# Five split pairs in place of three in layer two of a recommendation tower, with lows made by adding DMAs

**Profile.** How to read it: one execution, slowest core, us unless ns; L and a number is a source line. 1 busy time by engine, 2 the same in 40 slices (tenths; PEclk the granted TensorE clock), 3 DMA queues, 4 the chain that set the end, 5 groups by cost and what they waited for, 6 DMA issues and landing times.

```text
span 2190.0 us, 23317 instructions
## 1 busy us (share of the span) xinstructions
PE 2152.5 (98%) x6108; PEld 1156.5 (53%) x6108; DVE 1998.5 (91%) x974; ACT 1169.3 (53%) x4623; POOL 609.7 (28%) x418
## 2 busy tenths in 40 slices
PE   4999999999999999999999999999999999999998
PEld 1555555555555555555555555555555555555553
DVE  3999999999999999999999999999999999999982
ACT  1555555555655645645645645645645645645643
POOL 5565655655655655655000000000000000000000
PEclk9999999999999999999999999999999999999999
DMA  7766767766766767766656656656656656656630
GB/s 227 179 166 168 178 168 169 177 169 169 176 169 170 175 170 170 174 171 170 156 151 148 154 152 148 154 152 148 152 152 151 152 153 150 152 151 152 151 70 0
DMA packets 105725, 342.98 MB, mean 157 GB/s; under 512 B 19457, under 2 KB 19841, under 8 KB 105586
## 3 DMA queue, kind: packets, MB, share of 16 engines
q1 hardware_dynamic: 92562, 322.24, 59.6%
q0 software_dynamic: 13152, 20.60, 3.7%
HBM read 195.97 MB, written 12.59 MB: 95 GB/s over the span
## 4 chain that ended last, share of the span: by engine, by line
PE 96%; DMA 1%; ACT 1%; DVE 1%; POOL 0%; SPq 0%; issue 0%; ACTq 0%
PE ps L523 50%; PE ps L515 24%; PE ps L489 20%; PE ps L498 1%; PE ps L580 1%; DVE z L350 1%; ACT ps L404 0%; DMA x_arr<-x 0%; POOL gathered L264 0%; DMA rot<-field_rows 0%; DVE z_low L336 0%; PE ps L585 0%; PE ps L574 0%; PE ps L575 0%; DMA gathered<-in_table,row_no 0%
## 5 line engine op out<-in xcount | busy, mean ns | idle before, releaser
L350 DVE TENSOR_TENSOR z<-x_arr,rot 128x2048 f32<-128x2048 f32 x512 | 1154.3, 2286 | 115.2 <-PE ps L523 103.9
L523 PE MATMUL ps<-z,w_sb 128*128 128x512 f32 x2560 | 1143.4, 594 | 7.3 <-DVE z L350 7.2
L404 ACT ACTIVATE ps<-ps,b_sb 128x64 f32<-128x64 f32 x2048 | 597.9, 319 | 347.1 <-PE ps L515 347.0
L523 PEld LDWEIGHTS ps<-z,w_sb 128*128 128x128 f32 x2560 | 487.2, 190 | 547.4 <-issue 521.1
L404 ACT ACTIVATION_READ_ACCUMULATOR ps<-ps,b_sb 128x1 f32 x2048 | 492.2, 240 | 0.0
L264 POOL DMA_INDIRECT gathered<-in_table,row_no x256 | 449.8, 1757 | 104.1 <-issue 102.9
L436 ACT ACTIVATE z_high<-z 128x2048 fp32r<-128x2048 f32 x192 | 367.2, 1913 | 192.9 <-DVE z L350 192.7
L489 PE MATMUL ps<-z,w_sb 128*128 128x512 f32 x1024 | 460.4, 593 | 3.9 <-DVE z L322 3.9
L336 DVE TENSOR_TENSOR z_low<-z,z_high 128x2048 fp32r<-128x2048 f32 x192 | 438.9, 2286 | 6.3 <-ACT z_high L436 6.3
L515 PE MATMUL ps<-z_high,w_high 128*128 128x512 f32 x768 | 318.5, 495 | 0.0
L489 PEld LDWEIGHTS ps<-z,w_sb 128*128 128x128 f32 x1024 | 194.6, 190 | 224.7 <-issue 213.7
(11 more groups left out here) (32 smaller groups left out, 293.7 us busy)
## 6 DMA issues: line engine op xcount, KB each, us to landing
rot<-field_rows SPq DMA_DIRECT2D x256, 512.0 KB, 5.9
x_arr<-x SPq DMA_DIRECT2D x128, 512.0 KB, 7.7
x_arr<-x SPq DMA_DIRECT2D x256, 256.0 KB, 6.0
fields<-field_rows SPq DMA_DIRECT2D x63, 512.0 KB, 3.9
fields<-field_rows SPq DMA_DIRECT2D x63, 256.0 KB, 4.3
field_rows<-gathered POOLq DMA_DIRECT2D x62, 128.0 KB, 4.7
gathered<-in_table,row_no POOLq DMA_INDIRECT x256, 5.6
field_rows<-gathered POOLq DMA_DIRECT2D x62, 64.0 KB, 5.1
```

What stands on the lines that cost most here:

```text
L350: dve.tensor_tensor(z2[:, p % 4, :, :], x1_arr[:, k, 2 * ARR[p]:2 * ARR[p] + 2, :], rot[:, k, TILE[p]:TILE[p] + 1, :].to_broadcast([P, 2, N]),
L404: last = act.activation(ps[rows, half, at:at + D], ps[rows, half, at:at + D], ACT.Relu, bias=bias[rows, :], accum_out=sums[rows, e:e + 1])
L523: last = pe.matmul(ps[:, half, :], w2_sb[:, 2 * FULL.index(p) + a, :], z2[:, p % 4, a, half * HALF:(half + 1) * HALF], start=(begin and a ...
```

**Starting point.**

| what | before |
|---|---|
| median of 3 runs | 2191.86 us (2189.69 to 2193.44) |
| profiled execution: time / span | 2191.64 us / 2190.0 us |
| TensorE busy | 2152.5 us, 98% |
| VectorE busy | 1998.5 us, 91% |
| ScalarE busy | 1169.3 us, 53% |
| GpSimd busy | 609.7 us, 28% |
| chain that ended last | TensorE 96% (L523 50%, L515 24%, L489 20%) |
| DMA | 342.98 MB, mean 157 GB/s; the 16 engines 0.62 to 0.68 busy in the loop |

**Reference program.**

```python
# B=1024 examples, 32 tables, rows of 64 floats; e is (1024, 32, 64), fp32
def cin_layer(h, h0, W, b):                  # every pair of fields, element by element
    Wr = W.reshape(128, h.shape[1], 32)
    return relu(einsum('bhd,bmd,ohm->bod', h, h0, Wr) + b[None, :, None])
x1 = cin_layer(e, e, W1, b1)                 # layer one: 128 channels
x2 = cin_layer(x1[:, :64], e, W2, b2)        # layer two: 64 x 32 products, 128 channels
z  = concat([x1[:, 64:], x2], axis=1).sum(-1)
h  = relu(concat([z, dense_ctx], 1) @ W_top1 + b_top1)
y  = relu(h @ W_top2 + b_top2) @ W_top3
```

**Change tried.** Pairs 3, 5 and 7 are split as before (high by ScalarE, low by VectorE). Pairs 0 and 1 are split in a new way: ScalarE writes minus the rounded product into `zs`; TensorE multiplies that by minus the weights and by minus the weights' low part (`pair2_minus`, eight fp32r products per pair); then a DMA of GpSimd adds the product tile to `zs` in place, which leaves the low part, and TensorE multiplies that by the high weights (four products) near the end of the chunk. The leftover of layer one gets its low part in the same way, in place of `low16` on VectorE. Six product tiles `z` are shared by both layers, where there were two of layer one and four of layer two. The top layers' weights are loaded at the end, into `rot`. GpSimd's gathers are cut in halves, between which it issues the additions.

```diff
-SPLIT = (2, 4, 6)
-PE_ORDER = (0, 1, 3, 2, 5, 4, 7, 6)
+SUMMED = (0, 1)
+SPLIT = (3, 5, 7)
+PE_ORDER = (2, 3, 4, 5, 6, 0, 1, 7)
+SLOT1 = (2, 3)
+SLOT2 = (0, 1, 4, 5, 2, 3, 5, 4)
...
@@ gpsimd
+            def gate(i, n):
+                dst = bass.AP(tensor=gates.tensor, offset=i * (8 * 16) + n * 16, ap=[[16, 1], [1, 16]])
+                pool.dma_start(dst, ids_sb[0:1, 0:16]).then_inc(gate_passed, 16)
+            def add_leftover(i, k):
+                pool.wait_ge(z5_minus_ready, 2 * i + k + 1)
+                gate(i, 3 * (k % 2))
+                pool.dma_start(z5_parts[64:128, :].bitcast(F32), z5, accum_op=ALU.add).then_inc(z5_low_here, 16)
+            def add_products(i, k):
+                for d, p in enumerate(SUMMED):
+                    pool.wait_ge(minus_used, ND * (2 * i + k) + d + 1)
+                    gate(i, 3 * (k % 2) + d + 1)
+                    pool.dma_start(zs[:, d, :, :].bitcast(F32), z[:, SLOT2[p], :, :],
+                                   accum_op=ALU.add).then_inc(summed_here[d], 16)
...
+            with pool.Fori(0, GROUPS - 2) as i:
+                add_leftover(i, 1)
+                add_products(i, 0)
+                pool.wait_ge(stored, 16 * STORES * (i + 1))
+                pool.wait_ge(row_ready, 2 * i + 5)
+                row_numbers(i + 2, 1)
+                gathers(0)
+                pool.wait_ge(rows_here, 16 * (JG * (i + 2) + JG // 2))
+                pool.wait_ge(row_ready, 2 * i + 6)
+                add_leftover(i, 2)
+                add_products(i, 1)
+                row_numbers(i + 3, 0)
+                gathers(1)
+                store_group(i + 2)
...
@@ vector
             def phase(i, k):
+                products2(i, k, 0)
+                if exists(i, k, 1):
+                    low(i, k - 1, 2)
                 products16(i, k + 1)
                 products1(i, k + 1, 0)
-                products2(i, k, 0)
                 products2(i, k, 1)
                 products1(i, k + 1, 1)
-                low16(i, k + 1)
-                for p in range(2, PAIRS2):
-                    products2(i, k, p)
+                products2(i, k, 2)
+                products2(i, k, 3)
+                products2(i, k, 4)
+                low(i, k, 0)
+                products2(i, k, 5)
+                products2(i, k, 6)
+                low(i, k, 1)
+                products2(i, k, 7)
...
@@ scalar
+            def minus(i, k, d):
+                p = SUMMED[d]
+                act.wait_ge(z2_ready, PAIRS2 * (2 * i + k) + p + 1)
+                if exists(i, k, 1):
+                    act.wait_ge(mm2_done, PAIRS2 * (2 * i + k - 1) + PE_DONE[p])
+                act.activation(zs[:, d, :, :], z[:, SLOT2[p], :, :], ACT.Copy, scale=-1.0).then_inc(minus_ready, 1)
             def phase(i, k):
+                minus(i, k, 0)
                 high16(i, k + 1)
                 if exists(i, k, 1):
                     sum2(i, k - 1)
+                minus(i, k, 1)
                 high(i, k, 0)
                 relu1(i, k + 1)
+                sum1_begin(i, k + 1)
                 high(i, k, 1)
-                sum1(i, k + 1)
+                sum1_end(i, k + 1)
                 high(i, k, 2)
...
@@ tensor
+            def pair2_minus(i, k, d):
+                if d == 0 and exists(i, k, 2):
+                    pe.wait_ge(sum2_done, 2 * i + k - 1)
+                pe.wait_ge(minus_ready, ND * (2 * i + k) + d + 1)
+                w = slice(2 * d, 2 * d + 2)
+                parts(i, k, [(w2_minus[:, w, :], zs[:, d, :, :]), (w2_low[:, w, :], zs[:, d, :, :])],
+                      begin=(d == 0)).then_inc(minus_used, 1)
...
             def phase(i, k):
                 pair1(i, k + 1, 0)
-                pair2(i, k, PE_ORDER[0])
+                for d in range(ND):
+                    pair2_minus(i, k, d)
                 pair1(i, k + 1, 1)
                 apart16(i, k + 1)
-                for p in PE_ORDER[1:]:
+                for p in PE_ORDER:
                     pair2(i, k, p)
```

More of the change, by code:

```diff
@@ L40 @@
 ARR = (0, 0, 1, 1, 0, 1, 0, 1)
-SPLIT = (2, 4, 6)
-PE_ORDER = (0, 1, 3, 2, 5, 4, 7, 6)
-FULL = tuple(p for p in range(PAIRS2) if p not in SPLIT)
-NS = len(SPLIT)
+SUMMED = (0, 1)
+SPLIT = (3, 5, 7)
+PE_ORDER = (2, 3, 4, 5, 6, 0, 1, 7)
+PARTED = SUMMED + SPLIT
+FULL = tuple(p for p in range(PAIRS2) if p not in PARTED)
+NS, ND = len(SPLIT), len(SUMMED)
 SLOTS = 2
@@ L87, in build @@
         x1_arr = sb("x1_arr", [P, 2, 4, N])
-        z1 = sb("z1", [P, 2, 2, N])
-        z5 = sb("z5", [64, N])
+        z = sb("z", [P, 6, 2, N])
+        leftover = sb("leftover", [P, N])
+        z5, apart = leftover[0:64, :], leftover[64:128, :]
         z5_parts = sb("z5_parts", [P, N], F32R)
-        z2 = sb("z2", [P, 4, 2, N])
         z2_high = sb("z2_high", [P, SLOTS, 2, N], F32R)
         z2_low = sb("z2_low", [P, SLOTS, 2, N], F32R)
+        zs = sb("zs", [P, ND, 2, N], F32R)
         sums1 = sb("sums1", [P, EX])
@@ L99, in build @@
         w2_sb = sb("w2_sb", [P, 2 * len(FULL), O])
-        w2_high = sb("w2_high", [P, 2 * NS, O], F32R)
-        w2_low = sb("w2_low", [P, 2 * NS, O], F32R)
+        w2_high = sb("w2_high", [P, 2 * len(PARTED), O], F32R)
+        w2_low = sb("w2_low", [P, 2 * len(PARTED), O], F32R)
+        w2_minus = sb("w2_minus", [P, 2 * ND, O], F32R)
         b1_sb = sb("b1_sb", [P, 1])
@@ L105, in build @@
         feat_b = sb("feat_b", [P, B])
-        wt1a_sb = sb("wt1a_sb", [P, TOP1])
-        wt1b_sb = sb("wt1b_sb", [P, TOP1])
-        wt2_sb = sb("wt2_sb", [P, 4, TOP2])
         wt3_sb = sb("wt3_sb", [P, 2])
@@ L111, in build @@
         bt2_sb = sb("bt2_sb", [P, 2])
-        h1 = z2[:, 0:2, :, :].rearrange("p a b n -> p (a b) n")
-        h2 = z2[:, 2, :, :]
-        staged = z2[:, 0, :, :].rearrange("p a n -> p (a n)")
+        h1 = z[:, 0:2, :, :].rearrange("p a b n -> p (a b) n")
+        h2 = z[:, 4, :, :]
+        staged = z[:, 0, :, :].rearrange("p a n -> p (a n)")
         w2_all = staged[:, 0:2 * PAIRS2 * O].rearrange("p (t o) -> p t o", o=O)
-        staged = z2[:, 1, 0, :]
+        staged = z[:, 1, 0, :]
         w1b_sb = staged[:, 0:4 * O].rearrange("p (t o) -> p t o", o=O)
-        w5_sb = z2[:, 1, 1, 0:O]
+        w5_sb = z[:, 1, 1, 0:O]
         w5_high = z2_high[:, 0, 0, 0:O]
-        y_sb = z1[0:1, 0, 0, :]
+        y_sb = z[0:1, 5, 0, :]
+        base_sb = z[:, 4, 0, 0:B // REPS + JG].bitcast(I32)
+        wt1a_sb, wt1b_sb = rot[:, 0, 0, 0:TOP1], rot[:, 0, 0, TOP1:2 * TOP1]
+        wt2_sb = rot[:, 0, 1, :].rearrange("p (t o) -> p t o", o=TOP2)
         ps1 = [ctx.enter_context(nc.psum_tensor(f"ps1_{s}", [P, 2, HALF], F32)) for s in range(2)]
@@ L135, in build @@
         stored0, stored = sem("stored0"), sem("stored")
-        fields_here = sem("fields_here")
+        fields_here, apart_here = sem("fields_here"), sem("apart_here")
         rot_here = [[sem(f"rot_here{s}_{j}") for j in range(2)] for s in range(2)]
-        z1_ready, z5_ready, z5h_ready, z5_split = sem("z1_ready"), sem("z5_ready"), sem("z5h_ready"), sem("z5_split")
+        z1_ready, z5_ready, z5h_ready = sem("z1_ready"), sem("z5_ready"), sem("z5h_ready")
+        z5_minus_ready, z5_low_here = sem("z5_minus_ready"), sem("z5_low_here")
         z2_ready, high_ready = sem("z2_ready"), sem("high_ready")
         low_ready = sem("low_ready")
+        gate_passed = sem("gate_passed")
+        minus_ready, minus_used = sem("minus_ready"), sem("minus_used")
+        summed_here = [sem(f"summed_here{d}") for d in range(ND)]
         mm1_done, mm2_done = sem("mm1_done"), sem("mm2_done")
@@ L182, in _, with load_fields, load_apart @@
             sp.wait_ge(feat_zero, 1)
[L183 to L190, removed]
+            sp.dma_start(feat_b[0:DENSE, :], dense).then_inc(dense_here, 16)
+            for dst, src in ((wt3_sb, wt3), (bt1_sb, bt1), (bt2_sb, bt2)):
+                sp.dma_start(dst[:], src).then_inc(dense_here, 16)
+            def load_fields(i, k, dst=fields[:]):
+                sp.dma_start(dst, window(i, k, 0, step=0)).then_inc(fields_here, 16)
+            def load_apart(i, k):
+                sp.dma_start(apart, window(i, k, 0, count=APART, step=0)).then_inc(apart_here, 16)
             def load_rot(i, k, t):
@@ L214, in _ @@
             load_fields(0, 0)
+            load_apart(0, 0)
             for t in range(4):
                 load_rot(0, 0, t)
-            sp.wait_ge(fields_here, 32)
-            load_fields(0, 1, dst=x1_arr[:, 1, 0:2, :])
+            sp.wait_ge(fields_here, 16)
+            load_fields(0, 1, dst=x1_arr[:, 1, 0, :])
             for t in range(4):
                 load_rot(0, 1, t)
+            sp.wait_ge(z5_ready, 1)
+            load_apart(0, 1)
             def phase(i, k):
@@ L230, in phase @@
                 load_fields(i, k + 2)
+                load_apart(i, k + 2)
                 for t in range(4):
@@ L244, in _ @@
             spread_x1(LOOPS, 1)
+            sp.wait_ge(z2_ready, PAIRS2 * (CH - 1))
```

(191 more changed lines are left out.)

26 lines of the change are left out of this document (15 added, 11 removed).

**Effect.** Run time went up by 20.1%.

| what | after |
|---|---|
| median of 4 runs | 2631.6 us (2626.89 to 2641.4); before 2191.3 us |
| ratio after / before | 1.2013, 95% interval 1.1992 to 1.2033 |
| profiled execution: time / span | 2631.88 us / 2630.2 us |
| TensorE busy | 2222.6 us, 85% |
| VectorE busy | 1938.1 us, 74% |

The change makes the kernel 20% slower. The page after: the busy line, the two large DMA queues (packets, MB, share of 16 engines), the chain that ended last by engine and by line, two groups of instructions and two DMA issues (KB each, median us to landing).

A forecast was written before the change was run, and what follows sets the result against it. TensorE was taken to bound the kernel: 2192 us, minus 81 saved, plus 130 and 5 of waits for the second minus tile, made 2246 us. Predicted 2247 us, range 2222 to 2305 us.

The forecast's parts named there:

- TensorE's saving of 81 us: On TensorE, splitting two more pairs was to save 2 x 0.63 = 1.27 us per chunk, 81 us in 64 chunks.
- The wait for the second minus tile, 2.1 us per chunk: TensorE wants the tile 5.3 us into the chunk, ScalarE has it ready at about 7.4 us, behind sum2.
- 5.4 and 1.91 us: ScalarE's times from TensorE's first product of the next chunk: 5.4 us for sum2 and its copy, then 1.91 us for minus.
- 130 and 5 us: TensorE's waits for the second minus tile: 130 us over 62 chunks, some 5 us in the last, which has no pair1.
- The additions as ordinary traffic inside 3 us of slack: DMAs add 2.25 MB to 5.4 MB per chunk; x_arr has about 3 us of slack; more contention means towards 2300 us.
- the 33.7 us forecast for a chunk: Time forecast for one chunk of the changed kernel, with the total at 2246 us.

**Why the prediction failed: slower was right, 2247 us was 385 us short.**

**The main cause.** The adding DMAs hold the DMA engines more than twice as long as copies of the same bytes, 9.8 against 4.4 us of all 16 engines per chunk, and do so while x1 is spread over x_arr. The spread's 512 KB parts then land after 12.0 us in place of 7.7 us. VectorE waits about 7 us per chunk for them ahead of the low part of pair 7, TensorE waits about 4 us for that low part and runs the pair's products in part at half clock. With the additions made plain copies the kernel took 2283.8 us in place of 2631.6 us, and with additions over 64 of 2048 columns (called small additions below) 2282.0 us: about 350 us of the 440 us lost. TensorE's own account of the changed kernel against small additions agrees: 247.4 us more waiting for that low part, 2222.6 - 2100.2 = 122.4 us more busy time for the same products, and 22.6 us less waiting for the second minus tile make 347 us.

**TensorE's saving of 81 us: right per chunk.** Two more split pairs were to take 1.27 us off a chunk's 32.9 us. With small additions and, on ScalarE, the second minus tile made ahead of sum2, a chunk took 31.67 us and the kernel 2131.2 us, 60 us less than before. The rest went mainly at the start: layer one's last products of the second chunk began at 73.39 us in place of 61.39 us, 12 us later.

**The wait for the second minus tile, 2.1 us per chunk: right in cause and near in size.** ScalarE's sum2 stands ahead of it and starts only when TensorE has ended the chunk before. The prediction's terms for it, 5.4 and 1.91 us, make 7.3 us and not the 7.4 us that it used, so a wait of 2.0 us. It showed as 1.83 us in the changed kernel and 2.03 us with small additions. Moving that minus ahead of sum2, with small additions, took 2282.0 to 2131.2 us: 151 us, where 130 and 5 us had been put down. But the terms do not add up in the changed kernel itself: there the same step gave 2638.0 us, because TensorE's waits for the second minus tile fell by 104.9 us and those for the low part of pair 7 rose by 113.8 us.

**The additions as ordinary traffic inside 3 us of slack: wrong, and this step failed.** The prediction counted 2.25 MB more on top of 5.4 MB, saw that x_arr was wanted earlier, and took the effect as at most some 50 us. As ordinary traffic that would have held: plain copies of those bytes left the spread's landing at 7.7 us, VectorE waited 65.2 us in all for x_arr, and the time of 2283.8 us is that of small additions and inside the range. It is 37 us above the 2247 us, which the other two terms make up: 21 us of the saving did not come, and the second minus tile cost 16 us more than its 135 us. The addition's own price was not in any row of before, and nothing in the rows bounded it from above; the range should have been open to that side. The step also left out what a wait of 4 us does to TensorE: in the chunk shown pair 7 takes 5.2 us in place of 2.8 us at a granted clock of 0.50, about 2.4 us more, over a third of the way from the 33.7 us forecast for a chunk to the 40.5 us of that chunk; over the whole run it is the 122.4 us of busy time, 1.9 us per chunk. On this the Trainium skill ("TensorE: Matmul & The Clock Gate", Part 1: The HAM clock gate) says that an idle TensorE falls back to half rate; the trace agrees, with 0.50 after 4.19 us of idle time and 1.00 after 1.83 us.

**Was it the order rather than the additions?** In the changed kernel's own order it was the additions: with small ones that order cost VectorE only 1.2 us per chunk on x_arr. Other orders with whole additions won back less than two thirds of what small additions did. With VectorE making the low part of pair 7 ahead of the next chunk's first product the kernel took 2599.8 us: TensorE now waited 5.4 us for the second minus tile, the spread landed in 8.3 us, and DMA transfers held 3% of the chain, so that time is mostly the new order's. With the second minus first it took 2638.0 us, and with both 2428.0 us, 204 us less than the changed kernel, with the loads themselves slow (the spread landed in 14.5 us, the rot loads in 13.6 us). The best order tried with whole additions is 297 us behind the best tried with small ones; these are two different orders, and the low part first was not run with small additions.

**What stays open.** Why an addition takes the engines about twice the time of a copy is not seen in the trace, which shows no parts inside a DMA engine; that it must also read its destination fits the factor, but is only argued. The Trainium skill ("DMA: Bandwidth & Descriptors", section "SDMA does more than copy") has the adding units in line with the data stream of each engine; no run here shows the units, only that the stream held the engines longer.

**What to carry to other kernels.**

Price an adding DMA by a run of its own, not by its bytes: here it held the engines over twice as long as a copy of the same bytes, and the loads beside it paid. Where a wait on a load stands ahead of ready work in an in-order program, ask what the load meets in flight, for the work behind it inherits the whole delay. And when an engine's program places new work behind a step that starts only at a stage's end, the wait can be read from the old trace (here to within some 15%), but taking it out gains nothing while a longer wait stands behind it.

**What the runs showed of the hardware.**

An addition of 1 MB from SBUF to SBUF took 14.0 us to land and a copy of the same 1 MB 7.0 us; per chunk of 2 MB they held the 16 engines 9.8 and 4.4 us (by packet times, which overlap, so no pure transfer times). The landing time depends on the traffic beside it: with the low part first an addition landed in 9.8 us, while by the same sum it held the engines 9.5 us per chunk, 10.1 us with the second minus first and 10.2 us with both. With the additions in flight the DMA share was 1.01 to 1.03 at 197 to 244 GB/s. And TensorE's half clock behind a wait of about 4 us made one pair cost 5.2 us in place of 2.8 us; over the run the 247.4 us of such waits came with 122.4 us of extra busy time, about half as much again.
